# Splitting the negated row maxima into two bf16 halves on GpSimd before their transpose, and opening the next unit's maxima two steps later

**Profile.** One profiled execution on the slowest core, in us unless ns is written; L12 is line 12 of the kernel. 1 busy time (PEld: TensorE's weight loads), 2 busy tenths in 40 slices (PEclk: granted clock), 3 DMA queues, 4 the chain that ended last, 5 costly groups with the idle time before them and its releaser, 6 DMA issues. The chain is left out here.

```text
span 2172.6 us, 33692 instructions
## 1 busy us (share of the span) xinstructions
PE 1972.5 (91%) x12890; PEld 768.9 (35%) x12890; DVE 1560.9 (72%) x2905; ACT 1291.0 (59%) x2406; POOL 540.0 (25%) x409
## 2 busy tenths in 40 slices
PE   5899898997989899998998999899999999999976
PEld 3332322332323353533534433222335235334315
DVE  5677797797967649466465577888994995996804
ACT  1055585575756577754776555456874774784660
POOL 1126794661132201023012234302010101101100
PEclk9699999999999999999999999889999999999998
DMA  6733423322053302034112345220020020000000
GB/s 152 143 103 86 132 87 84 100 68 47 19 135 69 77 4 58 16 67 108 31 43 57 84 114 106 58 50 19 7 48 3 17 43 4 14 17 4 14 16 12
DMA packets 96249, 125.61 MB, mean 58 GB/s; under 512 B 25261, under 2 KB 80926, under 8 KB 90958
## 3 DMA queue, kind: packets, MB, share of 16 engines
q1 hardware_dynamic: 93774, 122.84, 23.9%
q10 hardware_dynamic: 2304, 0.53, 0.1%
HBM read 88.90 MB, written 24.74 MB: 52 GB/s over the span
## 5 line engine op out<-in xcount | busy, mean ns | idle before, releaser
L1689 ACT ACTIVATE PT<-ps 128x512 f32<-128x512 f32 (+1 forms) x2112 | 1109.0, 601 | 662.1 <-PE ps L1474 658.8
L1772 DVE TENSOR_REDUCE mx<-ps 128x1 f32<-128x512 f32 x2048 | 1284.4, 682 | 214.9 <-PE ps L1495 208.2
L1495 PE MATMUL ps<-KS,QS 49*128 49x512 bf16 x2048 | 735.6, 393 | 109.5 <-DVE mx L1772 58.1
L1474 PE MATMUL ps<-QS,KS 51*128 51x512 bf16 (+3 forms) x4224 | 809.3, 385 | 17.8 <-DMA QS<-mr 17.5
L1521 PE MATMUL ps<-PT,Vt 128*32 128x512 f32 (+1 forms) x4224 | 575.2, 617 | 0.0
L1495 PEld LDWEIGHTS ps<-KS,QS 49*128 49x128 bf16 x2048 | 187.9, 94 | 725.4 <-DVE mx L1772 459.9
L1474 PEld LDWEIGHTS ps<-QS,KS 51*128 51x128 bf16 (+3 forms) x4224 | 236.0, 96 | 234.6 <-ACT PT L1689 54.9
L2037 POOL TENSOR_TENSOR OD<-ON,OD 128x1024 f32<-128x1024 f32 x15 | 35.4, 2357 | 521.5 <-DMA OD<-scr_r 521.5
L1521 PEld LDWEIGHTS ps<-PT,Vt 128*32 128x32 f32 (+1 forms) x4224 | 83.8, 108 | 141.5 <-issue 139.2
L1616 PE MATMUL ps<-XT,big 128*128 128x256 f32 x512 | 123.8, 392 | 3.4 <-ACT big L1745 2.8
L1628 PE MATMUL ps<-big 128*128 128x256 f32 x512 | 114.8, 382 | 1.6 <-DVE big L1910 1.6
(11 more groups left out here) (109 smaller groups left out, 1110.1 us busy)
## 6 DMA issues: line engine op xcount, KB each, us to landing
scr<-S SPq DMA_DIRECT2D x27, 768.0 KB, 3.7
big<-in_mask_1x1xSxS_ik SPq DMA_DIRECT2D x16, 1024.0 KB, 7.1
QS<-scr SPq DMA_DIRECT2D x32, 384.0 KB, 9.5
KS<-scr SPq DMA_DIRECT2D x24, 384.0 KB, 8.7
QS<-scr SPq DMA_DIRECT2D x32, 256.0 KB, 6.9
ON<-Oe SPq DMA_DIRECT2D x256, 32.0 KB, 1.9
OD<-scr_r SPq DMA_DIRECT2D x32, 256.0 KB
KS<-scr SPq DMA_DIRECT2D x24, 256.0 KB, 4.7
```

The source lines that it names most:

```text
L1474: z = eng.matmul(ps[0:w, it.bank[1 - j], :], KS[lo:hi, part, pr, col:col + w], QS[lo:hi, part, u.qs, pr, :], start=part == 0, stop=part == ...
L1495: return eng.matmul(mbank(it)[:, 0:w], QS[lo:lo + MR, 0, u.qs, pr, 128 * it.tq:128 * it.tq + 128], KS[lo:lo + MR, 0, pr, it.lo:it.hi], sta ...
L1689: eng.activation(PT[0:w, it.pt * 4 + 2 * it.pp + 1 - k, :], ps[0:w, it.bank[k], :], ACT.Exp, scale=0.25).then_inc(S["exp_done"], 1)
L1772: eng.tensor_reduce(out=mx[:, u.b, c, it.i:it.i + 1], in_=mbank(it)[:, 0:it.hi - it.lo], axis=AX.X, op=ALU.max).then_inc(S["max_done"], 1)
```

**Starting point.**

- time, median of 3 (lowest to highest): 2174.44 us (2167.26 to 2174.94)
- the profiled execution: time, span: 2174.44 us, 2172.6 us
- TensorE matmul busy: 1972.5 us (91%)
- VectorE busy: 1560.9 us (72%)
- ScalarE busy: 1291.0 us (59%)
- GpSimd busy: 540.0 us (25%)
- DMA, mean: 58 GB/s

**Task.**

```python
def _attend(q, k, v):
    sc = q.shape[-1] ** (-0.5)
    a = jax.nn.softmax(jnp.einsum('bhnd,bhmd->bhnm', q, k) * sc, axis=-1)
    o = jnp.einsum('bhnm,bhmd->bhnd', a, v)
...
# block 0: x0, x1 are the two halves of the tokens
x0 = x0 + g_msa[:, 0][:, None, :] * _mha(_mod(_ln(x0), ...), ...)
ox = _attend(qx, ky, vy) @ crs_proj_w + crs_proj_b
oy = _attend(qy, kx, vx) @ crs_proj_w + crs_proj_b
...
# block 1
x = tgt + _mha(tgt, tgt, tgt, sa_..., tgt_mask)
x = _layernorm(x, g1, be1)
x = x + _mha(x, memory, memory, ca_..., None)
x = _layernorm(x, g2, be2)
x = x + (jax.nn.relu(x @ w1 + b1) @ w2 + b2)
x = _layernorm(x, g3, be3)
```

**Change tried.** After VectorE has reduced `nm`, GpSimd writes its bf16 part and the bf16 rest of it side by side into a new tile `nm2` of 128x32 (two small operations). TensorE transposes `nm2` in bf16 into 32x128, where it transposed `nm` in float32 into 16x128. VectorE copies the 32x128 result to `mr` in one operation, where it did a copy and a subtraction. The two DMAs read the two halves of 16 rows. `LEAD` goes from 9 to 7. `nm` is free again once GpSimd has read it.

```diff
-LEAD = 9
+LEAD = 7
...
-        sems("nm_ready", "mr_hi", "mr_done", "m_in")
+        sems("nm_ready", "nm_split", "mr_done", "m_in")
...
-        mr = sb("mr", [16, 2, 2, P], BF16)
+        nm2 = sb("nm2", [P, 2, 2, 16], BF16)
+        mr = sb("mr", [32, 2, P], BF16)
...
             def fin_a():
...
+                it.nm2_free = mark.get(("nm2_free", u.b), 0)
+                it.split = up("nm_split", 2)
+                mark["nm_free", u.b] = it.split
+                u.split = it.split
                 fins.append([0, fin_b])
 
             def fin_b():
                 it = item("fin_b")
-                it.u, it.nm, it.last = u, u.nm, u.last.m_ready
+                it.u, it.split, it.last = u, u.split, u.last.m_ready
                 take_m(it)
-                mark["nm_free", u.b] = it.m_ready
+                mark["nm2_free", u.b] = it.m_ready
                 it.mr_free = mark.get(("mr_free", u.b), 0)
-                it.hi = up("mr_hi")
                 it.mr = up("mr_done")
...
# TensorE
                 elif it.kind == "fin_b":
                     for name, v in it.m_need:
                         q.wait_ge(S[name], v)
-                    q.wait_ge(S["nm_ready"], it.nm)
-                    q.wait_ge(S["ident"], 2)
-                    eng.transpose(mbank(it)[0:16, 0:P], nm[:, it.u.b, :], identF[:]).then_inc(S["m_ready"], 1)
+                    q.wait_ge(S["nm_split"], it.split)
+                    eng.transpose(mbank(it)[0:32, 0:64].bitcast(BF16), nm2[:, it.u.b, :, :].rearrange("p t k -> p (t k)"),
+                                  identB[:]).then_inc(S["m_ready"], 1)
...
# ScalarE's queue
-                        load(eng, QS[49 + t:50 + t + 64:64, 0, u.qs, 2 * u.hg:2 * u.hg + 2, :], mr[:, u.b, t, :],
+                        load(eng, QS[49 + t:50 + t + 64:64, 0, u.qs, 2 * u.hg:2 * u.hg + 2, :], mr[16 * t:16 * t + 16, u.b, :],
                              "m_in")
...
# VectorE
                 elif it.kind == "fin_a":
                     u = it.u
                     q.wait_ge(S["max_done"], it.red)
-                    q.wait_ge(S["m_ready"], it.nm_free)
+                    q.wait_ge(S["nm_split"], it.nm_free)
                     eng.tensor_reduce(out=nm[:, u.b, :], in_=mx[:, u.b, :, 0:u.nparts], axis=AX.X, op=ALU.max,
                                       negate=True).then_inc(S["nm_ready"], 1)
                 elif it.kind == "fin_b":
                     q.wait_ge(S["m_ready"], it.m_ready)
                     q.wait_ge(S["m_in"], it.mr_free)
-                    o = mbank(it)[0:16, 0:P]
-                    eng.tensor_copy(mr[:, it.u.b, 0, :], o).then_inc(S["mr_hi"], 1)
-                    q.wait_ge(S["mr_hi"], it.hi)
-                    eng.tensor_tensor(mr[:, it.u.b, 1, :], o, mr[:, it.u.b, 0, :], ALU.subtract).then_inc(S["mr_done"], 1)
+                    eng.tensor_copy(mr[:, it.u.b, :], mbank(it)[0:32, 0:64].bitcast(BF16)).then_inc(S["mr_done"], 1)
...
# GpSimd
             for it in items:
-                if it.kind == "stats":
+                if it.kind == "fin_a":
+                    b = it.u.b
+                    q.wait_ge(S["nm_ready"], it.nm)
+                    q.wait_ge(S["m_ready"], it.nm2_free)
+                    eng.tensor_copy(nm2[:, b, 0, :], nm[:, b, :]).then_inc(S["nm_split"], 1)
+                    q.wait_ge(S["nm_split"], it.split - 1)
+                    eng.tensor_tensor(nm2[:, b, 1, :], nm[:, b, :], nm2[:, b, 0, :], ALU.subtract).then_inc(S["nm_split"], 1)
+                elif it.kind == "stats":
```

**Effect.** Run time went up by 1.2%.

The kernel after takes 2198.68 us (median; 2193.55 to 2200.25) where the kernel before took 2172.01 us beside it: ratio 1.012, 95% interval 1.0094 to 1.0148, so 26.7 us slower.

What follows compares the result with a forecast made beforehand. The prediction took TensorE to bound the attention stages, with VectorE counting where TensorE waits for it. Savings of 11.5 and 14 us, about 25, counted two thirds, less 0 to 3 for LEAD, gave 17 us less: 2157 us, range 2136 to 2176.

Steps and rivals of the forecast that it cites:

- LEAD was counted as 0 to 3 us of loss: Moves of the maxima before the second pass: about four steps left instead of six, 0 to 3 us of loss.
- two steps of slack before the transpose keep GpSimd off the path: GpSimd's two small operations ahead of TensorE's transpose: two steps of slack, so they should cause no waits.
- the way to the other side that it named: Second pass waits for moved maxima, 0.5 us for each of 64 units, about 2186 us; slower by over 0.5%: chance 0.11.
- 25 us off the chain, two thirds of it counted: Chain of the maxima on TensorE and VectorE, 64 units: savings of about 25 us, two thirds counted as gain.
- 11.5 us off TensorE: Transpose of the maxima: about 100 ns in bf16 for 280 ns in float32, 0.18 us saved 64 times.
- 14 us off the waits for the end of the chain: Weight loads of the next maxima: 50 waits for VectorE, 41.2 us in all, each 0.28 us shorter.
- TensorE sets the pace: Attention stages: TensorE busy 193.43 of 200 us, so an instruction taken from it is nearly all gain.

**Why the prediction was wrong.**

**The main cause.** The kernel became 26.7 us slower (2172.0 to 2198.7 us) because its chain from the maxima to the second pass lost slack (`LEAD` 7 for 9) while it crosses two busy places, the DMA engines and GpSimd. With LEAD alone at 7 the kernel took 2187.9 us: the two small DMAs that move a unit's maxima share the DMA engines with bulk loads of projected rows that SyncE issues at about the same time; it can be 12 us from their issue until the second pass goes on (issued at 274.7 us, released at 287.3 us), and two steps less are left for it. With those bulk loads held back behind the moves the same kernel took 2153.0 us, and the kernel after, held back the same way, 2169.8 us; with `LEAD` at 9 and the loads held back it was 2160.5 us, so without the split `LEAD` at 7 costs nothing once the collision is gone. The rest is GpSimd: at LEAD 7 its split stands behind 2.3 us operations of a layer norm in its order, TensorE waited 17.1 us for it in 7 places, and with the split put ahead at three of them the kernel took 2188.2 us, the same as with LEAD alone at 7. Held-back loads and the earlier split together were not run.

**The forecast.** It was 17 us faster, 2157 us, range 2136 to 2176 us. The sign and the range missed.

**Step that failed: LEAD was counted as 0 to 3 us of loss.** It was 14.6 us (1.0064, interval 1.0042 to 1.0086). The forecast counted steps, about four between issue of the move and its use, and took for granted that a DMA of 4 KB lands within them. The trace of before already showed six waits of up to 5.9 us for the moves with six steps of slack, so their landing was not always short. Six rare waits were taken as a reason to count next to nothing, where they were the places at which the slack was already used up. With LEAD alone at 7 the waits went from 17.5 us in 6 to 30.4 us in 7 places: four became longer by 0.4 to 2.9 us, one became shorter, one went, and two of 3.2 and 4.5 us are new. The Trainium skill, "DMA: Bandwidth & Descriptors", section "Queues, rings and completion order", says that the queues of SyncE and of ScalarE each own one ring on each of the same 16 DMA engines, which take their packets in turn. The trace agrees in so far as the moves, on ScalarE's queue, landed late while the loads of SyncE's queue kept the DMA share at 1.00 (281 to 287 us). By that page a queue of its own does not keep a small DMA apart from a bulk load, and holding the bulk load back did. Why taking turns lets the moves land as late as they did is not shown.

**Step that failed: two steps of slack before the transpose keep GpSimd off the path.** TensorE works in order, so where GpSimd is late TensorE stands. It was late most where long operations stood ahead: 2.36 + 2.34 us of a layer norm three times (2.79 us of waiting each), and mask work, layer norm statistics and a split of projections once (4.56 us). With LEAD at 9 these waits are 7.2 us in 5 places, as the split then comes ahead of the layer norm. That is why the two edits cost 26.7 us together but -2 (the split) and +14.6 us (LEAD) alone. The forecast looked at the two edits one by one; the way to the other side that it named, less slack together with a GpSimd in the chain, was the one that happened, with waits in a few places and not half a microsecond in each of 64 units.

**Step that failed: 25 us off the chain, two thirds of it counted.** The forecast took 11.5 us off TensorE and 14 us off the waits for the end of the chain. With only the split, and LEAD at 9, the kernel took 2171.3 us against 2173.3 us beside it: nothing that can be measured. Two readings were wrong. First, a size: the bf16 transpose was taken as 100 ns and measured 232 ns, so TensorE saved 0.05 us and not 0.18 us per unit, 3 us in all; a quarter of a 512-column matmul is no measure of a short one. The trace of before had a nearer row, a bf16 matmul of 65 columns at 193 ns:

```profile
L1544 PE MATMUL ps<-KS,QS 49*128 49x65 bf16 x256 | 14.5, 193 | 2.3 <-issue 2.0 <-DVE mx L1772 0.2
```

The Trainium skill, "TensorE: Matmul & The Clock Gate", section "Part 4: PE-mode transpose", gives about 275 ns for a bf16 transpose of 128x128 in one kernel's context; the 232 ns here are near that and not near 100 ns. Second, the meaning of a row: 41.2 us in 50 waits for `mr` are waits of weight loads, which overlap running matmuls. Among the waits of matmuls there was none for VectorE's end of the chain (`mr`, line 1793); the matmuls waited only for the moves behind it. When the chain was shortened those waits vanished and "issue" took their place (107.6 to 145.1 us), and TensorE's idle time stayed at 200 us. 20.6 us less of VectorE's time bought nothing either; why is not shown beyond this: TensorE's waits for the reductions did not fall (58.1 to 62.7 us). In the other direction VectorE is not free: 28.3 us more on it, with the split put there at LEAD 9, took the kernel to 2197.4 us.

**Step that held:** TensorE sets the pace. With LEAD at 7 and the bulk loads held back, the waits of its matmuls for the moves fell by 22.1 us, its idle time fell by 22.0 us, and its matmuls took 6.3 us less besides. That they gain too fits the granted clock, which is lower for a while behind a long wait (0.77 over the 8 us behind one of 6.27 us).

**What to carry to other kernels.**

Before taking slack out of a prefetch, look for the few places where its consumer already waits: there the slack is already used up, and how late the small DMA lands beside bulk traffic can be read from them. A step taken away costs at those places, and can make new ones. A small DMA on a short leash should be issued ahead of the bulk loads, by a wait if needed, which was worth 35 us here at one LEAD and 11 us at the other. Read the gain of a shorter chain from waits of matmuls and not of weight loads, and when work moves to another engine look at what stands ahead of it in that engine's order, again after every change of the schedule.

**What was not expected of the hardware.**

- Two DMAs of 4 KB took some 12 us from issue to use, with the DMA engines fully busy (share 1.00 over the last 6 us); with the loads of the other queue held back behind them, both had landed within 1.7 us of the second one's issue.
- A bf16 transpose of 128x32 values into 32x128 took 232 ns on the mean, a float32 one of 128x16 values 280 ns.
- After 6.27 us of waiting TensorE ran at a granted clock of 0.77 over the next 8 us; matmul busy time in the whole kernel rose by 14.5 us although the transposes took 3 us less.
- Two VectorE operations on 128x16 values (258 and 225 ns on the mean, 175 ns by the median, single ones up to 1.26 us), for each of 64 units, cost 26 us in the time of the kernel against the same two on GpSimd (198 and 219 ns), though VectorE is busy for only 72% of the span.
